# A graph network's edge stages: edge values laid out by one product of 18 rows, blocks prepared ahead, and dense cells evicted and cleared two at a time

## The diff under test

In `source_tops` the sum of a product with 3 rows (the parts of the value) and one with 9 rows (a constant and the bits) becomes one product with 18 rows: 3 parts, 8 bits and 7 inverted bits. All 18 rows lie in one DRAM tensor, so a block has one store in the place of two and a part one load in the place of two. VectorE prepares block b + 1 after 12 of the 16 groups of block b; only the last block is still prepared after `tops_of(0)`. In `dense` ScalarE evicts two neighbouring cells with one instruction and clears two banks with one, from a tile of four prepared cells (`fresh`); the register with the number of products that a pair needs is loaded right after the eviction before it. There are four stage buffers of two cells in the place of eight of one. The core of the diff:

```diff
+ROWS = 3 + BITS + BITS - 1
...
-                for dram, tile in ((m.bits_dram, bits), (m.values_dram, values)):
-                    sp.dma_start(dram[:, edges].rearrange("n (k e) -> k n e", e=P), tile[:, b % 2, :, :]).then_inc(stored, 16)
+                sp.dma_start(m.edge_rows_dram[:, edges].rearrange("n (k e) -> k n e", e=P), planes[:, b % 2, :, :]).then_inc(stored, 16)
                 sp.dma_start(m.lo_dram[edges].rearrange("(k e) -> k e", e=P), lo_b[:, b % 2, :]).then_inc(stored, 16)
-                sp.wait_ge(stored, 48 * (b + 1))
+                sp.wait_ge(stored, 32 * (b + 1))
                 for q in range(b * PARTS, (b + 1) * PARTS):
                     if q >= 2:
                         sp.wait_ge(laid, per_part * (q - 1))
                     cols = slice(q * PART * P, (q + 1) * PART * P)
-                    sp.dma_start(right[q % 2][1:, :], m.bits_dram[:, cols]).then_inc(part_in[q % 2], 16)
-                    sp.dma_start(parts[q % 2][:, :], m.values_dram[:, cols]).then_inc(part_in[q % 2], 16)
+                    sp.dma_start(right[q % 2][:, :], m.edge_rows_dram[:, cols]).then_inc(part_in[q % 2], 16)
...
-                v.memset(right[k][0:1, :], -BITS * BIT).then_inc(cleared, 1)
-            step(v.memset(ones3[:, :], 1.0))
             dve.wait_ge(made, 1)
             step(v.tensor_copy(own_i[:, :], m.pcol[:, :]))
             step(v.tensor_tensor(own_bits[:, :], own_i[:, 0:1].to_broadcast([P, BITS]), shifts[:, :, 0], ALU.arith_shift_right))
             step(v.tensor_scalar(own_bits[:, :], own_bits[:, :], 1, None, ALU.bitwise_and))
-            step(v.memset(code[:, :], BIT))
-            step(v.tensor_scalar(code[:, 1:], own_bits[:, :], 2 * BIT, -BIT, ALU.mult, ALU.add))
+            step(v.memset(code[:, :], 1.0))
+            step(v.tensor_scalar(code[:, 3:3 + BITS], own_bits[:, :], BIT, -BIT, ALU.mult, ALU.add))
+            step(v.tensor_scalar(code[:, 3 + BITS:], own_bits[:, 0:BITS - 1], -BIT, None, ALU.mult))
...
-                step(v.tensor_scalar(bits[:, b % 2, :, :], shifted[:, :, :], 2 * BIT, -BIT, ALU.mult, ALU.add))
+                step(v.tensor_copy(planes[:, b % 2, 3:3 + BITS, :], shifted[:, :, :]))
+                step(v.tensor_scalar(planes[:, b % 2, 3 + BITS:, :], shifted[:, 0:BITS - 1, :], -1.0, 1.0, ALU.mult, ALU.add))
                 step(v.tensor_copy(lo_b[:, b % 2, :], lo_i[:, :]))
                 step(v.tensor_scalar(ev[:, :], rows[:, b % 2, :, 2], m.beta[:, 0:1], None, ALU.mult))
-                split3(dve, step, v, ev[:, :], [values[:, b % 2, k, :] for k in range(3)], rest[:, :], back[:, :])
+                split3(dve, step, v, ev[:, :], [planes[:, b % 2, k, :] for k in range(3)], rest[:, :], back[:, :])
...
+            prep(0)
             for b in range(KB):
                 if b == KB - 1:
                     tops_of(0)
-                prep(b)
+                    prep(b)
                 for i in range(b * P // 8, (b + 1) * P // 8):
+                    if i == b * P // 8 + 12 and b + 1 < KB - 1:
+                        prep(b + 1)
                     dve.wait_ge(laid, i + 1)
                     v.tensor_reduce(top[:, i * 8:(i + 1) * 8], psum[:, i % 3, :, :], AX.X, ALU.max).then_inc(peaked, 1)
...
-                            nc.tensor.matmul(out, ones3[:, :], parts[q % 2][:, at0:at0 + 512], start=True, stop=False, skip_group_check=True)
-                            last = nc.tensor.matmul(out, left[:, :], right[q % 2][:, at0:at0 + 512], start=False, stop=True, skip_group_check=True)
+                            last = nc.tensor.matmul(out, left[:, :], right[q % 2][:, at0:at0 + 512], start=True, stop=True, skip_group_check=True)
...
-STAGES = 8
+STAGES = 4
+HALVES = [range(c, min(c + 2, NCELLS)) for c in range(0, NCELLS, 2)]
...
-        stage = sb("stage", [P, STAGES, PLANES, P])
-        blank, diag = sb("blank", [P, WIDTH]), sb("diag", [P, PLANES, P])
+        stage = sb("stage", [P, STAGES, 2, PLANES, P])
+        fresh = sb("fresh", [P, 4, PLANES, P])
...
-            for c in range(NCELLS):
-                d, t = c // NT, c % NT
-                sp.wait_ge(evicted, c + 1)
-                sp.dma_start(m.ac_dram[t][:, :, d * P:(d + 1) * P], stage[:, c % STAGES, :, :]).then_inc(stored[c % STAGES], 16)
+            for i, cs in enumerate(HALVES):
+                sp.wait_ge(evicted, i + 1)
+                for c in cs:
+                    d, t = c // NT, c % NT
+                    sp.dma_start(m.ac_dram[t][:, :, d * P:(d + 1) * P], stage[:, i % STAGES, c % 2, :, :]).then_inc(stored[i % STAGES], 16)
             for k in range(STAGES):
-                sp.wait_ge(stored[k], 16 * len(range(k, NCELLS, STAGES)))
+                sp.wait_ge(stored[k], 16 * sum(len(cs) for cs in HALVES[k::STAGES]))
 
         @block.scalar
         def _(act):
-            act.wait_ge(cleared, 4)
-            for c in range(NCELLS):
-                full = spots[:, c % SPOTS, 0:WIDTH]
-                if c < NCELLS - 1:
-                    end = act.value_load(m.ends_row[0:1, c:c + 1], min_val=1, max_val=NCH)
+            def end_of(i):
+
+                return act.value_load(m.ends_row[0:1, 2 * i + 1:2 * i + 2], min_val=1, max_val=NCH)
+
+            act.wait_ge(cleared, 3)
+            end = end_of(0)
+            for i, cs in enumerate(HALVES):
+                n, spot = len(cs), cs[0] % SPOTS
+                if i < len(HALVES) - 1:
                     act.wait_ge(summed, end)
                     act.nop(nofuse=True)
                 else:
                     act.wait_ge(summed, NCH)
-                if c >= STAGES:
-                    act.wait_ge(stored[c % STAGES], 16 * (c // STAGES))
-                nc.scalar.activation(stage[:, c % STAGES, :, :].rearrange("p k d -> p (k d)"), full, ACT.Copy).then_inc(evicted, 1)
-                q = c + SPOTS
+                if i >= STAGES:
+                    act.wait_ge(stored[i % STAGES], 32 * (i // STAGES))
+                nc.scalar.activation(stage[:, i % STAGES, 0:n, :, :].rearrange("p c k d -> p c (k d)"), spots[:, spot:spot + n, 0:WIDTH],
+                                     ACT.Copy).then_inc(evicted, 1)
+                if i + 1 < len(HALVES) - 1:
+                    end = end_of(i + 1)
+                q = cs[0] + SPOTS
                 if q < NCELLS:
-                    act.wait_ge(evicted, c + 1)
-                    fresh = diag[:, :, :].rearrange("p k d -> p (k d)") if q // NT == q % NT else blank[:, :]
-                    nc.scalar.activation(full, fresh, ACT.Copy).then_inc(freed, 1)
+                    on = [(q + k) // NT == (q + k) % NT for k in range(2)]
+                    first = 1 if on[1] else 2 if on[0] else 0
+                    act.wait_ge(evicted, i + 1)
+                    nc.scalar.activation(spots[:, spot:spot + 2, 0:WIDTH], fresh[:, first:first + 2, :, :].rearrange("p c k d -> p c (k d)"),
+                                         ACT.Copy).then_inc(freed, 2)
...
-            v.memset(blank[:, :], 0.0).then_inc(cleared, 1)
-            v.memset(diag[:, :, :], 0.0).then_inc(cleared, 1)
+            v.memset(fresh[:, :, :, :], 0.0).then_inc(cleared, 1)
             v.memset(zeros_b[:, :], 0.0).then_inc(cleared, 1)
-            dve.wait_ge(cleared, 3)
-            v.tensor_copy(diag[:, 1, :], m.ident[:, :])
+            dve.wait_ge(cleared, 2)
+            v.tensor_copy(fresh[:, 2, 1, :], m.ident[:, :])
```

More of the change, by code:

```diff
@@ L527, in source_tops @@
         lo_i, shifts, shifted = sb("lo_i", [P, P], I32), sb("shifts", [P, BITS, P], I32), sb("shifted", [P, BITS, P], I32)
-        bits, values, lo_b = sb("bits", [P, 2, BITS, P], BF16), sb("values", [P, 2, 3, P], BF16), sb("lo_b", [P, 2, P], BF16)
+        planes, lo_b = sb("planes", [P, 2, ROWS, P], BF16), sb("lo_b", [P, 2, P], BF16)
         ev, rest, back = sb("ev", [P, P]), sb("rest", [P, P]), sb("back", [P, P])
-        own_i, own_bits, code = sb("own_i", [P, 1], I32), sb("own_bits", [P, BITS], I32), sb("code", [P, 1 + BITS])
-        left, ones3 = sb("left", [1 + BITS, P], BF16), sb("ones3", [3, P], BF16)
-        right, parts = ([sb(f"{n}{k}", [h, PART * P], BF16) for k in range(2)] for n, h in (("right", 1 + BITS), ("parts", 3)))
+        own_i, own_bits, code = sb("own_i", [P, 1], I32), sb("own_bits", [P, BITS], I32), sb("code", [P, ROWS])
+        left = sb("left", [ROWS, P], BF16)
+        right = [sb(f"right{k}", [ROWS, PART * P], BF16) for k in range(2)]
         top, tile_row, dump = sb("top", [P, NCH]), sb("tile_row", [P, NCH]), sb("dump", [P, NCH])
@@ L544, in source_tops @@
         rows_in, part_in = [rows_in0, rows_in1], [sem("part_in0"), sem("part_in1")]
-        tiles_in, turned, copied, laid, peaked, seg_ready, seg_turned, seg_laid, spread, d_, cleared = (
-            sem(n) for n in ("tiles_in", "turned", "copied", "laid", "peaked", "seg_ready", "seg_turned", "seg_laid", "spread", "d", "cleared"))
+        tiles_in, turned, copied, laid, peaked, seg_ready, seg_turned, seg_laid, spread, d_ = (
```

(21 more changed lines are left out.)

## What the kernel has to compute

```python
def _L0_gnn_ref(feat, edge_weight, src, dst, beta, eps):
    norm_h = feat / jnp.maximum(jnp.linalg.norm(feat, axis=-1, keepdims=True), 1e-12)
    e = beta[0] * edge_weight
    seg_max = jax.ops.segment_max(e, src, num_segments=n)
    ex = jnp.exp(e - seg_max[src])
    seg_sum = jax.ops.segment_sum(ex, src, num_segments=n)
    p = ex / seg_sum[src]
    msg = norm_h[src] * p[:, None]
    h = jax.ops.segment_sum(msg, dst, num_segments=n)
    return (1.0 + eps[0]) * feat + h
...
h = jnp.maximum(_layernorm(x, axis=-1), 0.0)
x = x + _L0_gnn_ref(h, edge_weight, src, dst, L0_gnn_beta, L0_gnn_eps)
h = jnp.maximum(_layernorm(x, axis=-1), 0.0)
x = x + _L1_gnn_ref(h, edge_index, ...)   # GAT over the same edges
...
```

## The kernel as it stood

| | |
|---|---|
| time, median of 3 runs | 7020.96 us (7019.91 to 7022.29) |
| profiled execution | 7024.98 us, its span in the trace 7023.2 us |
| busy share of the span, TensorE / VectorE / ScalarE / GpSimd | 66% / 57% / 24% / 22% |
| last of the GpSimd scatters of the edges begins | 1204.7 us |
| loads of blocks 7, 8, 9 and 10 in `source_tops` are issued | 1208.1, 1239.1, 1280.6 and 1321.4 us |
| last product of `source_tops` that a reduction waits for (L687) | 1435.3 us |
| products of `dense` (L869), first and last | 1614.3 and 2787.4 us |

### Profiler output for the unedited kernel

The page is one execution under the profiler, slowest core; times in us unless marked ns, Lnnn a source line. Parts: engine busy times, 40 slices in busy tenths (PEclk is TensorE's granted clock), DMA queues, the critical chain, the costliest instruction groups (busy, mean ns, idle before and its releaser), DMA issues. The chain is left out here.

```text
span 7023.2 us, 54854 instructions
## 1 busy us (share of the span) xinstructions
PE 4662.8 (66%) x16370; PEld 2624.1 (37%) x16371; DVE 4025.9 (57%) x4166; ACT 1696.6 (24%) x2479; POOL 1561.9 (22%) x1634
## 2 busy tenths in 40 slices
PE   3413131448987689899888888788877886444443
PEld 1101010125543345489433348633324443333332
DVE  6412121768874467779899979899991002111112
ACT  0000000002677730044455530145541003000000
POOL 1677776000000000000000000000000000777775
PEclk9999999999998899955899985599998998555555
DMA  3001000062455520555333337433335665222221
GB/s 55 6 7 12 8 11 11 15 224 86 136 148 147 147 83 39 197 147 172 98 114 112 113 107 194 124 115 110 113 102 220 248 234 156 52 53 53 53 53 50
DMA packets 614221, 724.44 MB, mean 103 GB/s; under 512 B 86667, under 2 KB 546729, under 8 KB 595031
## 3 DMA queue, kind: packets, MB, share of 16 engines
q1 hardware_dynamic: 561810, 664.94, 30.6%
q0 software_dynamic: 52144, 56.00, 3.4%
HBM read 539.90 MB, written 180.85 MB: 103 GB/s over the span
## 5 line engine op out<-in xcount | busy, mean ns | idle before, releaser
L1001 POOL DMA_INDIRECT ring<-rel_dram,rel_pair x806 | 763.1, 947 | 5011.1 <-SPq L67 4765.8
L869 PE MATMUL total<-to,from 128*128 128x384 f32 x2816 | 1022.7, 519 | 156.4 <-ACT total L814 142.2
L1552 PE MATMUL sums<-acc,hw 128*64 128x392 f32 x2144 | 744.6, 503 | 138.0 <-DVE acc L1486 137.6
L1032 PE MATMUL total<-ring,onehot 128*128 128x128 f32 x1612 | 416.8, 440 | 589.0 <-DMA ring<-rel_dram,rel_pair 589.0
L869 PEld LDWEIGHTS total<-to,from 128*128 128x128 f32 x2816 | 545.6, 200 | 633.7 <-issue 343.9
L516 POOL DMA_INDIRECT cells_dram<-rec,place x742 | 715.8, 965 | 226.1 <-issue 216.3
L1012 DVE TENSOR_SCALAR onehot<-iota,loc_pair 128x128 f32<-128x128 f32 x806 | 182.3, 290 | 813.0 <-PE total L1032 813.0
L1032 PEld LDWEIGHTS total<-ring,onehot 128*128 128x128 f32 x1612 | 358.3, 327 | 647.9 <-issue 647.9
L1552 PEld LDWEIGHTS sums<-acc,hw 128*64 128x64 f32 x2144 | 269.0, 138 | 579.9 <-issue 305.6
L809 ACT ACTIVATE stage<-total 128x384 f32<-128x384 f32 x625 | 306.4, 490 | 553.6 <-PE total L869 470.5
L676 PE MATMUL tp<-ident,rows 128*128 128x128 f32 x33 | 10.0, 439 | 637.3 <-DMA rows<-cells_dram 637.3
(11 more groups left out here) (353 smaller groups left out, 6403.9 us busy)
## 6 DMA issues: line engine op xcount, KB each, us to landing
strip<-ac_dram SPq DMA_DIRECT2D x100, 1600.0 KB, 6.7
count<-ac_dram SPq DMA_DIRECT2D x200, 784.0 KB, 4.2
ac_dram<-stage SPq DMA_DIRECT2D x625, 192.0 KB, 2.3
lo_row<-lo_dram SPq DMA_DIRECT2D x44, 1024.0 KB, 7.1
h<-ac_dram SPq DMA_DIRECT2D x26, 1600.0 KB, 8.2
acc<-ac_dram SPq DMA_DIRECT2D x24, 1600.0 KB, 9.2
rel_dram<-rows SPq DMA_DIRECT2D x25, 1024.0 KB, 5.4
mask_dram<-mask SPq DMA_DIRECT2D x25, 800.0 KB, 5.7
```

The lines of the kernel that those rows point to most:

```text
L869: nc.tensor.matmul(spots[:, at(spot), 0:WIDTH].rearrange("p o n -> p (o n)"), from_[:, n % RING, u, :], to[:, n % RING, u, :, :].rearrange ...
L1001: pool.indirect_dma_start(ring[:, j % SLOTS, :], None, m.rel_dram[:, :], bass.IndirectOffsetOnAxis(ap=m.rel_pair[:, j:j + 1], axis=0)).the ...
L1032: last = nc.tensor.matmul(total[:, at(col, D)], onehot[:, j % U, :], ring[:, j % SLOTS, :], start=False, stop=False, skip_group_check=True)
L1552: last = nc.tensor.matmul(psum[kk * 2 * HC:(kk + 1) * 2 * HC, banks(i) + q, 0:PIECE], hw[:, t, k, :], p[n % 3][:, piece], start=t == 0, st ...
```

## Timing with the edit

Run time went down by 3.3%.

The kernel after the change takes 6785.94 us (median of 8 runs, 6780.21 to 6789.98), against 7020.58 us before, measured beside it: a ratio of 0.9665, 95% interval 0.9655 to 0.9676, which is 234.6 us faster. I had forecast 6823 us, 37 us too slow; the measured time lies 1 us inside the lower edge of the range (6785 us).

What follows compares the result with a forecast made beforehand. Late `source_tops` blocks were taken as bound by VectorE, the sparse stretch of `dense` by ScalarE, the stretches around it by TensorE. Gains of 43 and 155 us, together 198, gave 6823 us, 8 in 10 between 6785 and 6870.

Steps and rivals of the forecast that it cites:

- `source_tops` matters only after GpSimd's last scatter, and there VectorE's reductions set the pace, not TensorE's products: `source_tops`: only blocks 7 to 10, after 1208 us, count; VectorE does 16 groups near 1.2 us, 19.5 in place of 27.
- A block takes about 28 us, the stage saves 43: `source_tops`: about 28 us a block after 41.5; three blocks give 13 us each, the last 7, less a microsecond a block.
- In `dense` ScalarE sets the pace between about 1910 and 2535 us, and TensorE before and behind: `dense`: ScalarE does 75 cells in 100 us, 1.33 us each; the stretches before and behind are TensorE bound and stay.
- A pass over 768 elements takes 0.83 us: ScalarE in `dense`: 0.83 us, interpolated between 490 ns for 384 elements and 1602 for 1568.
- With 0.15 us of gap a pair takes 1.85 to 1.9 us, 0.94 for each cell: ScalarE in `dense`: passes of 0.83 us and 0.15 us of gap make 1.85 to 1.9 us a pair, 0.94 a cell.
- Some low clock takes back about 8 us in the sparse windows: Sparse windows of `dense`: 400 us with 300 cells of one chunk each give 110 us after some low clock.
- my 155: Gain claimed in `dense`: first window 6 us, second 25, the next 400 us 110, the rest 14; sum 155 us.
- It would end slower if the throttle held TensorE at 1.2 GHz through the stretch: `dense`: 573 chunks at twice 0.64 us take 733 us in place of 625; kernel about 7086 us; slower had chance 0.02.
- A milder form: the gap stays at 0.35 us, 6860 us: ScalarE in `dense`: the cell gap stays at 0.35 us, which gives a kernel of 6860 us.

## Looking back

### Why the prediction was right in its direction and too small in its size

The main cause of the gain is ScalarE's pace in the sparse stretch of `dense`, where most cells have one chunk (a chunk is 128 edges, one product). It fell from 1.33 to 0.82 us for each cell, and `dense` from 1173.1 to 966.2 us between its first and last product. What held the pace before was the load of the register that ScalarE waits against. Moving it alone, from just ahead of that wait to behind the eviction before, gave 167 us; two cells for each pass alone, which also halves the number of loads, gave 176 us; both together gave 201 us. The four forms of ScalarE's loop, measured with the same `source_tops`:

| ScalarE's loop | us for each cell | clear to next eviction, start to start | `dense`, first to last product | kernel |
|---|---|---|---|---|
| one cell, register loaded before the wait | 1.33 | 0.73 to 0.91 us | 1173.6 us | 6987.3 us |
| one cell, loaded after the eviction before | 0.94 | 0.43 | 1004.7 | 6820.1 |
| two cells, loaded before the wait | 0.90 | 0.89 to 0.92 | 994.3 | 6810.9 |
| two cells, loaded after the eviction before (the change) | 0.82 | 0.75 | 966.2 | 6785.9 |

The load has rows of its own in the trace, under ScalarE's sequencer (ACTq): the load itself and a step on the register behind it. Between 2100 and 2280 us in the kernel before, with the least, median and greatest duration in ns:

```profile
L802 ACTq TENSOR_LOAD <-ends_row x135: 278/460/582, 2099.5 to 2279.3; - x135
L802 ACTq FUSED_REGOPS  x135: 147/147/147, 2100.1 to 2279.9; - x135
```

And four single loads: two of the kernel before, one with two cells and the load before the wait, one of the kernel after:

```profile
L802 ACTq TENSOR_LOAD <-ends_row x1: 419/419/419, 2100.9 to 2100.9; - x1
L802 ACTq TENSOR_LOAD <-ends_row x1: 550/550/550, 2102.2 to 2102.2; - x1
L801 ACTq TENSOR_LOAD <-ends_row x1: 578/578/578, 2102.1 to 2102.1; - x1
L801 ACTq TENSOR_LOAD <-ends_row x1: 567/567/567, 2101.6 to 2101.6; - x1
```

In the first three the load starts with the clear, at 2100.9, 2102.2 and 2102.1 us, and the next eviction comes 0.75, 0.88 and 0.92 us later: 0.42, 0.55 and 0.58 us of load, 0.15 us of the step behind it, and 0.18 to 0.19 us of the rest, the wait among it. In the kernel before, the spacing is the length of the load and 0.33 us in 129 of 133 cells of this window. So the length of the load sets the spacing, whether the clear lasts 0.49 us (one cell) or 0.81 us (two), and also where the bracket behind an eviction names TensorE. Behind the short clear this leaves 0.24 to 0.41 us of idle time for every cell; behind the long one about 0.1 us for every two. With the load early the limit is the clear itself.

The two parts overlap (167 and 176 us alone, 201 together), because both take away the same idle time: pairing halves the number of loads and covers each by a longer clear. What pairing has beyond that is the cheaper pass: 0.80 us for 768 elements against 2 x 0.49.

The Trainium skill, in Perfetto Trace Analysis, section "DVE / Act Engine Instruction (TENSOR_ADD, Activation, etc)", says that the sequencer pushes an instruction into a wait queue and is then ready to fetch the next one. The trace agrees: in the kernel after, the load that stands behind an eviction in the program starts at 2101.6 us and that eviction only at 2102.23 us. The load runs while the clear of the pair before (2101.48 to 2102.29 us) still does.

Step by step:

- *`source_tops` matters only after GpSimd's last scatter, and there VectorE's reductions set the pace, not TensorE's products.* Right. A reduction came every 1.14 us in place of 1.70. I had 1.2.
- *A block takes about 28 us, the stage saves 43.* It took 29.2 us, and the stage saved 34 us by the medians (38 in the profiled execution). `prep` took 6.7 us, as I had it, and 16 reductions 18.2 us instead of 19.5, but four reductions cover only part of the trip through DRAM: 4.0 to 4.3 us of it stay open in each block, where my sum left room for about 2. GpSimd's last scatter began at 1208.3 us, not at 1204.7, which moved the whole chain; in the other four kernels with the new `source_tops` it began at 1206.7 to 1209.8 us. Some 2 us of the shift stand already at its first instruction (265.9 us against 264.0); why is not shown. With blocks prepared at their start a block took 33.8 us and the kernel 10.6 us more, so the single product is the greater part of this gain (7.7 of 12.3 us a block).
- *In `dense` ScalarE sets the pace between about 1910 and 2535 us, and TensorE before and behind.* Right: in the windows ahead of and behind that stretch TensorE is 100% busy in both kernels.
- *A pass over 768 elements takes 0.83 us.* It took 0.79 to 0.81. The straight line between the two rows that I named, 490 ns for 384 elements and 1602 ns for 1568, gives 0.85 us and not 0.83, and the 1.85 us that I put down for a pair follows from 0.85 (2 x 0.85 + 0.15). The Trainium skill, in ScalarE: Activation LUTs, section "Rules for kernel authors", budgets about 0.3 us for each instruction whose bias is a pointer operand, and 0.83 ns for each element. The slope agrees with this trace (802 - 490 ns over 384 elements, 0.81 ns each); the 0.3 us is not tested here, as these passes are copies without such a bias.
- *With 0.15 us of gap a pair takes 1.85 to 1.9 us, 0.94 for each cell.* This is the term that was mis-sized. The pair took 1.63 us: 0.88 us from eviction to clear and 0.75 from clear to eviction. The two passes are 1.60 us of it, so the gap is 0.03 us in place of 0.15 to 0.2. I had kept a part of the old 0.35 us of "register load and waits", although the diff moves exactly this load behind the eviction. Of the 0.25 us by which my 1.88 was too long, 0.10 lay in the passes and the rest in the gap. Between 2000 and 2300 us the kernel after did 361 cells, 0.83 us each; at 0.94 they would have taken 39 us more.
- *Some low clock takes back about 8 us in the sparse windows.* It didn't: the granted clock was 1.00 there, with TensorE 82 to 90% busy in the three faster forms in place of about 70%. With the 39 us this makes 47 of the 52 us by which `dense` (207 us) beat my 155, by this estimate.
- *It would end slower if the throttle held TensorE at 1.2 GHz through the stretch.* The clock went the other way, from 0.86 to 1.00 of full clock. Nor did the clock set the pace before: ScalarE did 75 cells in 100 us at 1.00 (1900 to 2000 us) as at 0.85 (2200 to 2300 us).
- *A milder form: the gap stays at 0.35 us, 6860 us.* It didn't stay. Even with the load put back before the wait, two cells for each pass had 0.20 us (a pair of 1.82 us with passes of 0.81), and the kernel took 6810.9 us.

By the medians `dense` gave 201 us where I had 155, and `source_tops` 34 where I had 43, which leaves the 37 us between forecast and result. In the spans it is 52 us too little, 5 too much and 3 us that the rest of the kernel took longer, 44 us together. The two misses go opposite ways, and that the time still lay in my range, by 1 us, is partly luck: with the full 43 us from `source_tops` it would have been below it.

### What to carry to other kernels

Where an engine waits against a register, look at what stands between its last long instruction and the wait, and load the register while a long instruction runs: here moving that one load gave 167 us, nearly as much as halving the number of passes and loads (176 us). Two changes that remove the same idle time don't add; price the second by what is left once the first is in, and take a gap between instructions out of the sum altogether when the diff moves its cause away. When the pace is set by one engine, price a cell by the spacing of starts (1.33 us) and not by busy time (0.98 us).

### What the hardware showed beside this

ScalarE's successive passes overlap when nothing holds them back: with the load early, an eviction starts 0.06 us before the end of the clear ahead of it, at both sizes (0.43 against 0.49 us, 0.75 against 0.81). The eviction of 384 elements itself is then 479 ns in the mean, not 490.

The products of `source_tops` follow each other more slowly than the clock's row lets one expect. With 3 or 9 rows and 512 columns in bf16 they come every 0.427 us in the kernel before (four in the 1.71 us from one reduction to the next), and the window on them has a granted clock of 1.00:

```profile
1224.00:1229.00 5.00, 5.00 (x13) 1.75 (x12) 2.45 (x2) 0.00 (x0) 0.00 (x0) 1.00 0.00 0
```

The Trainium skill, in TensorE: Matmul & The Clock Gate, section "Back-to-back issue gap", gives 512 columns a spacing of N / 1.2, or 427 ns, at the lower of the two clocks and N / 2.4 plus 2.5 ns at the higher. The spacing agrees with the lower one and the row says the higher. But the trace's record of the clock begins only at 1608 us in this execution, and the 1.00 of a window ahead of that means no more than that no lower clock is on record. Which of the two it was no run here settles; it costs nothing in this kernel after the change, since the reductions take longer than two such products.
